# Moving the first unit's small layers within a two-unit network kernel on TensorE

## The chip, the cores and the metric

The kernel runs on one core of a Trainium2 chip. The metric is the device time of one execution in microseconds (us), as the median of several runs. Engines are named as in the profile: PE is TensorE's matmul row and PEld its weight loads, DVE is VectorE, ACT is ScalarE, POOL is GpSimd, SP is SyncE (the suffix q is an engine's own queue, which issues DMAs).

## The reference

```python
wp = wfts @ ft_w.T + ft_b            # 1024 x 5120 by 5120 x 257, the same weights for both
bp = bfts @ ft_w.T + ft_b
w, wpsqt = wp[:, :256], wp[:, 256:]
b, bpsqt = bp[:, :256], bp[:, 256:]
acc = stm * concat([w, b]) + (1 - stm) * concat([b, w])     # 1024 x 512
x = clip(acc, 0, 1)
x = clip(x @ l1_w.T + l1_b, 0, 1)    # l1: 512 -> 32
x = clip(x @ l2_w.T + l2_b, 0, 1)    # l2: 32 -> 32
x = x @ l3_w.T + l3_b                # l3: 32 -> 1
out = x + (wpsqt + bpsqt) * (stm - 0.5)                     # 1024 x 1
```

Nearly all arithmetic is the first product. Below, "psq" is the last column's part (wpsqt + bpsqt) * (stm - 0.5).

## The kernel before

The 1024 samples are two units (phases) of 512. Each unit takes 20 slots; a slot holds two tiles of 128 features for all 512 samples of both colours (1024 columns). The 40 slots run in order. The weights are split into a high and a low part (`w_hi`, `w_lo`), so a slot is 16 main products of 128x512: two tiles, two halves of the 256 outputs (`m`), two parts, two blocks of 256 samples. They add up in four PSUM banks per unit, banks 0 to 3 for the first, 4 to 7 for the second (`acc_bank`). In the last three slots (`BODY` = 37 and on) the order is turned, so that the banks of the second unit finish one after another: the end sets, each of which ends with an `end_set_done`.

Everything is ordered by hand, by tables of slot numbers and by semaphores:

- SP loads each slot into a ring of six buffers (`raw`). A buffer is free when its slot is cast, checked and added.
- The cast of a slot into `x_cast` (four buffers) is done by ScalarE for the odd slots from 5 on and slot 24, by VectorE for the other even ones. A cast waits for `main_done` of the slot four before it, and TensorE waits for the cast at the first product of the slot.
- VectorE also adds up the psq column, two instructions of 128x1024 for most slots (line 558).
- ScalarE checks the low bits of the inputs, a pair of slots at a time (line 482). VectorE sums the checks (`low_sum`, ahead of its work for slot 38), TensorE reduces the sum over the partitions ahead of slot 36 (`PE_FLAG`, line 775) and VectorE makes the flag of it behind slot 39. If the flag is set, a general branch computes everything again (`pe_general` and its like, run 2); with these inputs it isn't taken. TensorE, ScalarE, VectorE and SP read the flag.

When a unit's banks are full, ScalarE copies the black half (`act_black`) and VectorE mixes it with the white half by the side to move (`dve_mix`, five instructions, the last one clamps: `hidden0`). Then the small layers follow in float32, the samples in quarters of 128:

- `pe_psq` 4 matmuls (of the psq column), `pe_l1` 16 in all, `pe_l2` 4, `pe_l3` 4 for the first unit, 1 for the second. Each of them is two records in the trace.
- `dve_hidden1` and `dve_hidden2` clamp between the layers: two instructions for the first unit, one for the second.
- For the first unit (run 0) ScalarE adds the bias to y (line 530) and issues the output's DMA itself (line 532). For the second (run 1) VectorE writes `y_last` (line 687) and SP issues the DMA (line 456).

Before the change the first unit's parts stand at these places: mixes at slots 23 and 24 of VectorE, psq and l1 ahead of slot 25 of TensorE (`PE_LAYERS`), hidden1 at slot 29 of VectorE (`DVE_HIDDEN`), l2 behind the flag's product ahead of slot 36, hidden2 behind the flag, l3 behind the last main product. l1, l2 and y write banks 0, 2 and 1, which the first unit has left.

Of the kernel before, what the change touches and what calls it, by code (L numbers as in the profile page):

```python
# [73 lines left out]
DVE_DRAIN = 18  # L74
ACT_BLACK = (23, 24)
DVE_MIX = (23, 24)
DVE_HIDDEN = 29
PSQ_FIRST = 38
PE_LAYERS = 25
LAST_CHECKS = 37  # L80
LOW_SUM = 38
PE_FLAG = 36
# [39 lines left out]
def build(nc, slab, x_block, x_first, w_one, w_pairs, x, w, consts, stm, out):  # L122
    with ExitStack() as ctx:
# [55 lines left out]
        PSQ_BANKS = (6, 2)  # L179
        L1_BANK = bank[:, 0, 0:P]  # L180
        L2_BANK = bank[:, 2, 0:P]
        Y_BANK = bank[:, 1, 0:P]
        Y_ROWS = bank[0:QUARTERS, 3, P:2 * P]
        FLAG_AT = bank[0:1, 3, 0:1]
# [142 lines left out]
        def dve_hidden2(dve, run):  # L327
            dve.wait_ge(l2_done[run], 1)
            if run == 1:
                nc.vector.tensor_scalar(hidden2[:, :], L2_BANK, 0.0, 1.0, ALU.max, ALU.min).then_inc(hidden2_ready[run], 1)  # L330
            else:
                nc.vector.tensor_scalar(hidden2[:, :], L2_BANK, con[:, C_B + 1:C_B + 2], 0.0,
                                        ALU.add, ALU.max).then_inc(hidden_step[run], 1)
                dve.wait_ge(hidden_step[run], 2)
                nc.vector.tensor_scalar(hidden2[:, :], hidden2[:, :], 1.0, None, ALU.min).then_inc(hidden2_ready[run], 1)
# [5 lines left out]
        def quarter(q):  # L341
            return slice(q * HID, (q + 1) * HID)
# [29 lines left out]
        def pe_l2(pe, run):  # L372
            pe.wait_ge(hidden1_ready[run], 1)
            for q in range(QUARTERS):
                done = nc.tensor.matmul(L2_BANK[quarter(q), :], con[quarter(q), C_W2:C_W2 + HID],  # L375
                                        hidden1[quarter(q), :], start=(run != 1), stop=True, skip_group_check=True)
            done.then_inc(l2_done[run], 1)

# [156 lines left out]
        def _(dve):  # L535
# [78 lines left out]
            for s in range(FIRST, SLOTS):  # L614
                if FIRST < s < PER and s % CH_SLOTS == 0:
                    lo_part(s // CH_SLOTS)
                if s == DVE_DRAIN:
                    dve.wait_ge(psq_taken, PAIRS)
                    dve.wait_ge(psq_added, KS * psq_before(s) - 1)
                    dve_drain(dve, 0, psq_drained)  # L620
                    dve.wait_ge(psq_drained, 1)
                if s == PER:
                    dve.wait_ge(side_landed, 16)
                    dve.wait_ge(psq_added, KS * psq_before(s))
                    dve.wait_ge(psq_bias_ready, 1)
                    dve_psq_sum(dve, 0, 0)
                if s == DVE_HIDDEN:
                    dve_hidden1(dve, 0)
                if s == LOW_SUM:
                    dve.wait_ge(low_checked, SLOTS // 2)  # L630
                    nc.vector.reduce_sum(low_sum[:, :], low_sums[:, :], AXIS_X).then_inc(low_sum_ready, 1)
                if s < PSQ_FIRST and s not in ACT_CAST:
                    cast_slot(s)
                for m in range(MT):
                    if s == DVE_MIX[m]:
                        dve.wait_ge(main_done, PER)
                        dve_mix(dve, 0, m, 0, BLKS, 0, m)
                if s == PER:
                    dve.wait_ge(psq_ready[0], 1)
                if s not in PE_PSQ:  # L640
                    wait_landed(dve, s)
                    add_psq(s)
                if s >= PSQ_FIRST and s not in ACT_CAST:
                    cast_slot(s)

            dve.wait_ge(flag_sum_ready, 1)
            nc.vector.tensor_scalar(flag[:, :], FLAG_AT, 1.0, None, ALU.min).then_inc(flag_ready, 1)
            dve_hidden2(dve, 0)
            dve.wait_ge(flag_ready, 1)
            general = dve.value_load(flag[0:1, 0:1], min_val=0, max_val=1)  # L650
            with dve.If(general == 1):
                dve.wait_ge(psq_added, KS * psq_before(SLOTS))
                dve.wait_ge(end_set_done, MT)
                for phase in range(PHASES):
                    for b in [acc_bank(phase, 0, 0) + i for i in range(2 * MT)] + [
                            PSQ_BANKS[phase] + i for i in range(BLKS)]:
                        nc.vector.memset(bank[:, b, :], 0.0).then_inc(g_zeroed, 1)
                    nc.vector.memset(psq_acc[:, :, :], 0.0).then_inc(g_zeroed, 1)
                    with dve.Fori(0, NCH) as c:
                        dve.wait_ge(g_chunk_done, c + (NCH * phase + 1))  # L660
                        nc.vector.tensor_copy(psq_slow[:, :], con[:, bass.ds(c * KC + C_WP, KC)]).then_inc(g_psq_w_ready, 1)
                    dve.wait_ge(g_phase_done, phase + 1)
                    dve.wait_ge(g_zeroed, (2 * MT + BLKS + 1) * (phase + 1))
                    dve_drain(dve, phase, g_drained)
                    dve.wait_ge(g_drained, phase + 1)
                    if phase == 0:
                        dve_psq_sum(dve, 0, 2)
                        for m in range(MT):
                            dve_mix(dve, 0, m, 0, BLKS, 2, m)
                        dve_hidden1(dve, 2)  # L670
                        dve_hidden2(dve, 2)
                wait_cast(dve, SLOTS - 1)
                for s in range(BODY, SLOTS):
                    nc.vector.tensor_scalar(x_cast[:, s % CASTS], w_hi[:, 0:2 * KC, :], 0.0, None,
                                            ALU.mult).then_inc(g_cast_zeroed, 1)
                dve.wait_ge(g_cast_zeroed, SPREAD)
# [3 lines left out]
            for b in range(BLKS):  # L680
                for m in range(MT):
                    dve.wait_ge(end_set_done, MT * b + m + 1)
                    dve_mix(dve, 1, m, b, b + 1, 1, MT * b + m)
            dve_hidden1(dve, 1)
            dve_hidden2(dve, 1)
            dve.wait_ge(y_done[1], 1)
# [4 lines left out]
        def _(pe):  # L691
# [21 lines left out]
            def pe_general(pe):  # L713

                pe.sem_inc(g_chunk_done, 1)
                for phase in range(PHASES):
# [15 lines left out]
                    if phase == 0:  # L732
                        pe.wait_ge(hidden0_ready[2], MT)
                        pe_psq(pe, 2)
                        for m in range(MT):
                            last = pe_l1(pe, m, 0, BLKS, m == 0)
                        last.then_inc(l1_done[2], 1)
                        pe_l2(pe, 2)
                pe.wait_ge(hidden2_ready[2], 1)
                pe.wait_ge(g_cast_zeroed, SPREAD)  # L740

            some_w = nc.const_aps.tensor(1.0, [P, P], BF16)
# [25 lines left out]
            for s in range(2, BODY):  # L768
                if s in PE_PAIRS:
                    pe.wait_ge(psq_w_ready, 1)  # L770
                    for first in PE_PAIRS[s]:
                        psq_products(first)
                if s == PE_FLAG:
                    pe.wait_ge(low_sum_ready, 1)
                    nc.tensor.matmul(FLAG_AT, low_sum[:, :], ones[:, 0:1], start=True, stop=True,
                                     skip_group_check=True).then_inc(flag_sum_ready, 1)
                    pe_l2(pe, 0)
                if s == PER:
                    pe.wait_ge(psq_drained, 1)
                if s == PE_LAYERS:  # L780
                    pe.wait_ge(ones_set, 4)
                    pe.wait_ge(hidden0_ready[0], MT)
                    pe_psq(pe, 0)
                    for m in range(MT):
                        last = pe_l1(pe, m, 0, BLKS, m == 0)
                    last.then_inc(l1_done[0], 1)
                if s == CH_SLOTS:
                    pe.wait_ge(lo_first_ready, 3)
                elif s == CH_SLOTS + 1 or (s < PER and s % CH_SLOTS == 0):
                    pe.wait_ge(lo_ready, s // CH_SLOTS + 1)  # L790
                if s >= FIRST:
                    wait_cast(pe, s)
                for kk in range(KS):
                    if s < FIRST:
                        pe.wait_ge(cast_first_ready, FIRST_CASTS[KS * s + kk])
                    for m in range(MT):
                        for part in range(2):
                            for b in range(BLKS):
                                last = main_product(s, kk, m, part, b)
                last.then_inc(main_done, 1)  # L800

            for b in range(BLKS):
                for m in range(MT):
# [7 lines left out]
                    if (b, m) == (0, 1):  # L811
                        pe.wait_ge(flag_ready, 1)
                        general = pe.value_load(flag[0:1, 0:1], min_val=0, max_val=1)
                        with pe.If(general == 1):
                            pe_general(pe)
            pe_l3(pe, 0)
            pe_biases(pe)
            for m in range(MT):
                pe.wait_ge(hidden0_ready[1], m + 1)
# [2 lines left out]
            for m in range(MT):  # L822
                pe.wait_ge(hidden0_ready[1], MT + m + 1)
                last = pe_l1(pe, m, 1, BLKS, False)
            last.then_inc(l1_done[1], 1)
            pe_l2(pe, 1)
            pe_l3(pe, 1)

# [49 lines left out]
```

## Time and profile before

| | |
|---|---|
| runs, median (lowest to highest) | 166.85 us (165.88 to 167.91), 3 runs |
| profiled execution | 166.99 us, span 165.2 us |
| granted TensorE clock | 0.997 of full |
| PE, DVE, ACT busy | 158.8, 141.4, 122.6 us |
| DMA | 48.12 MB, nothing to load after about 132 us |

The span runs from the first to the last event of the profile. A time such as 100.07 is counted from its start. Where the timeline groups several instructions, its duration reaches from the first one's start to the last one's end, so for pipelined matmuls the distance between starts tells the rate. The end of a matmul is modelled.

### The profile page before, as it was taken

To read this page: it belongs to the slowest core of one execution; us is meant where nothing else is said; L and a number is where in the kernel's file an instruction comes from. 1 tells how busy PE (TensorE), PEld (TensorE's weight loads), DVE (VectorE), ACT (ScalarE), POOL (GpSimd) and SP (SyncE) were. 2 spreads that over 40 slices of the span, in tenths; PEclk is the share of its full clock that TensorE was granted. 3 is DMA by queue.
4 is the path that set the end of the run, shared out by engine and by line. 5 is a ranking of instruction groups with operands and counts; after the bars stand their busy time and mean duration, and the time that the engine had idled before them with its cause. 6 is when DMAs were issued, how large, how long until landed. Compare 5 with 4: busy or idle time off the path is not lost.

```text
span 165.2 us, 2087 instructions
## 1 busy us (share of the span) xinstructions
PE 158.8 (96%) x785; PEld 125.1 (76%) x785; DVE 141.4 (86%) x161; ACT 122.6 (74%) x80; POOL 1.7 (1%) x9
## 2 busy tenths in 40 slices
PE   8699999899999999999999999999999999998993
PEld 2478768688888886888888887888888888786871
DVE  0464797899995699999999999999999999977682
ACT  3238399699899999999999999979785996402110
POOL 4000000000000000000000000000000000000000
PEclk9999999999999999999999999999999999999998
DMA  5999999999999995999999572999999800000000
GB/s 163 386 410 410 422 359 424 424 410 406 431 416 419 423 413 167 405 430 419 423 423 417 238 260 60 413 375 331 351 331 333 355 0 0 2 0 4 4 0 0
DMA packets 8667, 48.12 MB, mean 291 GB/s; under 512 B 968, under 2 KB 1232, under 8 KB 4176
## 3 DMA queue, kind: packets, MB, share of 16 engines
q1 hardware_dynamic: 8648, 47.97, 73.5%
q8 instruction: 7, 0.11, 0.3%
q14 instruction: 4, 0.03, 0.1%
q10 hardware_dynamic: 8, 0.00, 0.0%
HBM read 47.97 MB, written 0.00 MB: 290 GB/s over the span
## 4 chain that ended last, share of the span: by engine, by line
PE 88%; DMA 8%; DVE 2%; SPq 1%; issue 1%
PE bank L694 84%; DMA raw<-x 4%; DMA raw<-x_first 3%; PE bank L366 2%; DVE x_cast L546 1%; PE bank L708 1%; PE bank L375 0%; PE bank L350 0%; DVE x_cast L590 0%; SPq L414 0%; PE bank L357 0%; SPq L416 0%; SPq L417 0%; PE bank L382 0%; PE bank L353 0%
## 5 line engine op out<-in xcount | busy, mean ns | idle before, releaser
L694 PE MATMUL bank<-x_cast,w_hi 128*128 128x512 f32 x320 | 101.3, 393 | 2.7 <-DVE x_cast L590 1.5
L694 PE MATMUL bank<-x_cast,w_lo 128*128 128x512 f32 x320 | 100.3, 389 | 0.0
L558 DVE SCALAR_TENSOR_TENSOR psq_acc<-raw,con,psq_acc 128x1024 f32<-128x1024 f32 x64 | 78.3, 1286 | 0.2 <-DMA raw<-x 0.2
L482 ACT ACTIVATE low_bits<-raw 128x4096 uint8<-128x4096 uint16 x20 | 72.3, 3613 | 1.4 <-DMA raw<-x 1.2
L694 PEld LDWEIGHTS bank<-x_cast,w_hi 128*128 128x128 f32 x320 | 59.3, 188 | 18.3 <-issue 5.2
L694 PEld LDWEIGHTS bank<-x_cast,w_lo 128*128 128x128 f32 x320 | 60.1, 188 | 12.6
L489 ACT CAST x_cast<-raw 128x2048 fp32r<-128x2048 f32 x19 | 36.3, 1908 | 10.6 <-PE bank L694 7.5
L546 DVE CAST x_cast<-raw 128x2048 fp32r<-128x2048 f32 x16 | 19.6, 1228 | 1.2 <-DMA raw<-x 1.1
L590 DVE CAST x_cast<-raw 128x1024 fp32r<-128x1024 f32 (+1 forms) x12 | 7.1, 601 | 8.1 <-DMA raw<-x_first 4.1
L538 DVE TENSOR_TENSOR w_lo<-raw,w_hi 128x1024 fp32r<-128x1024 f32 x8 | 9.8, 1225 | 4.6 <-ACT w_hi L473 4.6
L273 ACT ACTIVATE black<-bank,con 128x256 f32<-128x256 f32 (+1 forms) x6 | 3.3, 543 | 12.5 <-PE bank L694 12.5
L473 ACT CAST w_hi<-raw 128x1024 fp32r<-128x1024 f32 x8 | 8.4, 1044 | 2.9 <-DMA raw<-w 2.9
L493 ACT CAST w_hi<-raw 128x512 fp32r<-128x512 f32 (+1 forms) x5 | 2.7, 531 | 7.9 <-DMA raw<-w_pairs 5.3
L284 DVE SCALAR_TENSOR_TENSOR diff<-bank,con,black 128x256 f32<-128x256 f32 (+1 forms) x6 | 3.4, 572 | 2.6 <-ACT black L273 2.6
L565 DVE TENSOR_TENSOR w_lo<-raw,w_hi 128x512 fp32r<-128x512 f32 (+1 forms) x5 | 2.9, 583 | 1.7 <-ACT w_hi L493 1.7
L745 PE MATMUL bank<-const-bfloat16-1.0 128*128 128x512 bf16 x9 | 3.6, 578 | 0.8 <-PEq L872 0.8
L482 ACT ACTIVATION_READ_ACCUMULATOR low_bits<-raw 128x1 f32 x20 | 3.7, 187 | 0.0
L366 PE MATMUL bank<-hidden,con 128*32 128x128 f32 x64 | 3.4, 275 | 0.0
L292 DVE SCALAR_TENSOR_TENSOR hidden<-bank,con,diff 128x256 f32<-128x256 f32 (+1 forms) x6 | 3.4, 567 | 0.0
L306 DVE TENSOR_TENSOR psq_acc<-psq_acc 128x1024 f32<-128x1024 f32 x2 | 2.5, 1226 | 1.0 <-issue 0.9
L296 DVE TENSOR_SCALAR hidden<-hidden 128x512 f32<-128x512 f32 (+1 forms) x6 | 3.1, 516 | 0.2
L288 DVE TENSOR_TENSOR diff<-diff,side 128x256 f32<-128x256 f32 (+1 forms) x6 | 3.1, 515 | 0.2
(51 smaller groups left out, 29.5 us busy)
## 6 DMA issues: line engine op xcount, KB each, us to landing
raw<-x SPq DMA_DIRECT2D x35, 1024.0 KB, 8.1
raw<-x_first SPq DMA_DIRECT2D x9, 512.0 KB, 8.4
raw<-w SPq DMA_DIRECT2D x8, 512.0 KB, 9.6
raw<-w_pairs SPq DMA_DIRECT2D x3, 256.0 KB, 7.3
side<-stm SPq DMA_DIRECT2D x1, 512.0 KB, 12.2
raw<-slab SPq DMA_DIRECT2D x1, 384.0 KB, 3.3
raw<-x_block SPq DMA_DIRECT2D x1, 256.0 KB, 3.5
con<-consts SPq DMA_DIRECT2D x1, 249.0 KB, 8.6
```

The costliest lines, as they stand in the source:

```text
L284: nc.vector.scalar_tensor_tensor(by_block(diff[:, n0:n1]), white, bias, by_block(black[:, m, n0:n1]), ALU.add, ALU.subtract).then_inc(mix_ ...
L292: nc.vector.scalar_tensor_tensor(by_block(hidden0[:, MT + m, n0:n1]), white, bias, by_block(diff[:, n0:n1]), ALU.add, ALU.subtract).then_i ...
L366: done = nc.tensor.matmul(L1_BANK[quarter(q), :], con[:, C_W1 + i * HID:C_W1 + (i + 1) * HID], hidden0[:, i, q * P:(q + 1) * P], start=(be ...
L473: nc.scalar.copy(w_hi[:, c * KC:(c + 1) * KC, :], w_raw[:, w_place(c)]).then_inc(hi_ready, 1)
L482: nc.scalar.activation(low_bits[:, :, :], words.rearrange("p k (n h) -> p k n h", h=2)[:, :, :, 0], ACT.Copy, accum_out=low_sums[:, pair:p ...
L489: nc.scalar.copy(x_cast[:, s % CASTS], x_raw[:, s % RING]).then_inc(act_cast_ready, 1)
L538: nc.vector.tensor_tensor(w_lo[:, c * KC:(c + 1) * KC, :], w_raw[:, w_place(c)], w_hi[:, c * KC:(c + 1) * KC, :].bitcast(F32), ALU.subtrac ...
L546: nc.vector.tensor_copy(x_cast[:, s % CASTS], x_raw[:, s % RING]).then_inc(dve_cast_ready, 1)
L558: done = nc.vector.scalar_tensor_tensor(acc, x_raw[:, s % RING, kk], weight, acc, ALU.mult, ALU.add)
L590: nc.vector.tensor_copy(x_cast[:, s % CASTS, kk, cols], x_raw[:, s, kk, cols]).then_inc(cast_first_ready, 1)
L694: return nc.tensor.matmul(bank[:, acc_bank(s // PER, m, b), :], (w_hi, w_lo)[part][:, tile_place(k), m * P:(m + 1) * P], x_cast[:, s % CAS ...
L745: nc.tensor.matmul(WARM_BANK, some_w, some_x, start=True, stop=True)
```

## The change

The first unit's psq product and l1 move from ahead of slot 25 to slot 36, behind the flag's product. Its l2 moves from there to behind the last main product, where l3 stood, and writes bank 4 (the first bank of the second unit to be emptied) in place of bank 2. Its l3 moves behind the last l1 of the second unit. VectorE's hidden1 moves from slot 29 to behind the flag, its hidden2 from there to behind the last mix. ScalarE's y and its DMA wait for the later l3. The general branch loses its own l2 and hidden2, since these now come behind it.

```diff
-DVE_HIDDEN = 29
-PE_LAYERS = 25
...
+        L2_FIRST_BANK = bank[:, acc_bank(1, 0, 0), 0:P]
...
-                if s == DVE_HIDDEN:
-                    dve_hidden1(dve, 0)
...
             nc.vector.tensor_scalar(flag[:, :], FLAG_AT, 1.0, None, ALU.min).then_inc(flag_ready, 1)
-            dve_hidden2(dve, 0)
+            dve_hidden1(dve, 0)
...
                     dve_mix(dve, 1, m, b, b + 1, 1, MT * b + m)
+            dve_hidden2(dve, 0)
             dve_hidden1(dve, 1)
             dve_hidden2(dve, 1)
...
                                      skip_group_check=True).then_inc(flag_sum_ready, 1)
-                    pe_l2(pe, 0)
-                if s == PER:
-                    pe.wait_ge(psq_drained, 1)
-                if s == PE_LAYERS:
                     pe.wait_ge(ones_set, 4)
                     pe.wait_ge(hidden0_ready[0], MT)
                     pe_psq(pe, 0)
                     for m in range(MT):
                         last = pe_l1(pe, m, 0, BLKS, m == 0)
                     last.then_inc(l1_done[0], 1)
+                if s == PER:
+                    pe.wait_ge(psq_drained, 1)
...
-            pe_l3(pe, 0)
+            pe.wait_ge(hidden0_ready[1], 1)
+            pe_l2(pe, 0)
             pe_biases(pe)
...
             last.then_inc(l1_done[1], 1)
+            pe_l3(pe, 0)
             pe_l2(pe, 1)
             pe_l3(pe, 1)
```

TensorE ahead of slot 36, in the order of before (240 is ahead of slot 25, L353 is psq, L366 l1, L375 l2, L775 the flag's product, L694 main products):

```order
240 L353 MATMUL bank<-psq,pick 32x128 [waits psq_ready0,hidden0_ready0,ones_set]
241 L353 MATMUL bank<-psq,pick 32x128 x3
242 L366 MATMUL bank<-hidden,con 32x128 x16
243 L694 MATMUL bank<-x_cast,w_hi 128x512 [waits act_cast_ready]
...
342 L775 MATMUL bank<-ones,low_sum 1x1 [waits low_sum_ready]
343 L375 MATMUL bank<-hidden,con 32x128 [waits hidden1_ready0]
344 L375 MATMUL bank<-hidden,con 32x128 x3
```

and in the order of the changed kernel, where lines count from one to four fewer:

```order
339 L771 MATMUL bank<-ones,low_sum 1x1 [waits low_sum_ready]
340 L352 MATMUL bank<-psq,pick 32x128 [waits psq_ready0,hidden0_ready0,ones_set]
341 L352 MATMUL bank<-psq,pick 32x128 x3
342 L365 MATMUL bank<-hidden,con 32x128 x16
343 L691 MATMUL bank<-x_cast,w_hi 128x512 [waits dve_cast_ready]
```

The twenty matmuls of psq and l1 now stand in the stop with the flag's product; slot 25 has none ahead of it.

TensorE behind the last main product, before (L386 and L382 are l3, L357 and L359 the biases):

```order
454 L694 MATMUL bank<-x_cast,w_lo 128x512
455 L386 MATMUL bank<-hidden,con 32x128 [waits hidden2_ready0]
456 L386 MATMUL bank<-hidden,con 32x128 x3
457 L357 MATMUL bank<-ones,con 128x128
458 L359 MATMUL bank<-ones,con 128x128
...
467 L366 MATMUL bank<-hidden,con 32x128 [waits hidden0_ready1]
468 L366 MATMUL bank<-hidden,con 32x128 x3
469 L375 MATMUL bank<-hidden,con 32x128 [waits hidden1_ready1]
```

and in the changed kernel (L374 is l2, L385 l3):

```order
450 L691 MATMUL bank<-x_cast,w_lo 128x512
451 L374 MATMUL bank<-hidden,con 32x128 [waits hidden1_ready0,hidden0_ready1]
452 L374 MATMUL bank<-hidden,con 32x128 x3
453 L356 MATMUL bank<-ones,con 128x128
...
463 L365 MATMUL bank<-hidden,con 32x128 [waits hidden0_ready1]
464 L365 MATMUL bank<-hidden,con 32x128 x3
465 L385 MATMUL bank<-hidden,con 32x128 [waits hidden2_ready0]
466 L385 MATMUL bank<-hidden,con 32x128 x3
467 L374 MATMUL bank<-hidden,con 32x128 [waits hidden1_ready1]
```

The first unit's l2 has the place of its l3, and the l3 stands between the last l1 and the second unit's l2. On VectorE the changed kernel has, behind the last mix (L295 is its clamp, L319 and L329 are hidden1 and hidden2 of the second unit):

```order
196 L295 TENSOR_SCALAR hidden<-hidden 128x2x256 [waits mix_step1]
197 L331 TENSOR_SCALAR hidden<-bank,con 128x128 [waits l2_done0]
198 L334 TENSOR_SCALAR hidden<-hidden 128x128 [waits hidden_step0]
199 L319 TENSOR_SCALAR hidden<-bank 128x128 [waits l1_done1]
200 L329 TENSOR_SCALAR hidden<-bank 128x128 [waits l2_done1]
```

Rows 197 and 198 are the first unit's hidden2, now between the last clamp and the second unit's hidden1.

## Rows read from the trace of the kernel before

**Rows 1.** The page, busy time of TensorE and the chain of waits by line.
```profile
PE 158.8 (96%) x785; PEld 125.1 (76%) x785; DVE 141.4 (86%) x161; ACT 122.6 (74%) x80; POOL 1.7 (1%) x9
...
PE bank L694 84%; DMA raw<-x 4%; DMA raw<-x_first 3%; PE bank L366 2%; DVE x_cast L546 1%; PE bank L708 1%; PE bank L375 0%; PE bank L350 0%; DVE x_cast L590 0%; SPq L414 0%; PE bank L357 0%; SPq L416 0%; SPq L417 0%; PE bank L382 0%; PE bank L353 0%
```

**Rows 2.** Timeline at slot 25: start us, duration us, engine, line, operation, count.
```profile
100.07 0.61 PE L694 MATMUL bank<-x_cast,w_lo 128*128 128x512 f32 x2
...
100.62 0.43 PE L353 MATMUL bank<-psq,pick 128*32 128x128 f32 x8
...
101.85 0.73 PE L694 MATMUL bank<-x_cast,w_hi 128*128 128x512 f32 x2
...
102.42 0.62 PE L694 MATMUL bank<-x_cast,w_lo 128*128 128x512 f32 x2
```

**Rows 3.** Timeline at slot 36.
```profile
141.42 0.61 PE L694 MATMUL bank<-x_cast,w_lo 128*128 128x512 f32 x2
...
142.09 0.42 PE L375 MATMUL bank<-hidden,con 32*32 32x128 f32 x8
...
142.44 0.73 PE L694 MATMUL bank<-x_cast,w_hi 128*128 128x512 f32 x2
```

**Rows 4.** Timeline, VectorE's additions and its cast of slot 26.
```profile
98.10 4.87 DVE L558 SCALAR_TENSOR_TENSOR psq_acc<-raw,con,psq_acc 128x1024 f32<-128x1024 f32 x4
...
102.89 1.22 DVE L546 CAST x_cast<-raw 128x2048 fp32r<-128x2048 f32 x1
```

**Rows 5.** TensorE at the start of slot 26, and the chain's piece over slots 25 to 35.
```profile
105.61 0.62 PE L694 MATMUL bank<-x_cast,w_hi 128*128 128x512 f32 x2
...
101.92 40.12 PE bank L694 x176
```

**Rows 6.** Timeline of VectorE, the cast of slot 28 and the sum of the checks.
```profile
108.80 1.22 DVE L546 CAST x_cast<-raw 128x2048 fp32r<-128x2048 f32 x1
...
138.91 0.19 DVE L631 TENSOR_REDUCE low_sum<-low_sums 128x1 f32<-128x20 f32 x1
```

**Rows 7.** Timeline near the start, a product that waits for a cast of VectorE.
```profile
9.38 0.69 DVE L590 CAST x_cast<-raw 128x1024 fp32r<-128x1024 f32 x1
...
10.13 1.20 PE L694 MATMUL bank<-x_cast,w_hi 128*128 128x512 f32 x4
...
11.16 1.07 PE L694 MATMUL bank<-x_cast,w_lo 128*128 128x512 f32 x4
```

**Rows 8.** Timeline, VectorE behind the flag.
```profile
144.98 0.33 DVE L332 TENSOR_SCALAR hidden<-bank,con 128x128 f32<-128x128 f32 x1
...
145.34 0.23 DVE L335 TENSOR_SCALAR hidden<-hidden 128x128 f32<-128x128 f32 x1
```

**Rows 9.** Chain of waits behind the last main product: start us, us, what.
```profile
157.97 0.35 PE bank L386 x8
...
160.90 0.66 PE bank L366 x8
...
161.92 0.47 PE bank L375 x8
```

**Rows 10.** Timeline of the other engines behind the last main product.
```profile
158.39 0.37 ACT L530 ACTIVATE y<-bank,con 128x128 f32<-128x128 f32 x1
...
158.78 1.11 ACTq L532 DMA_DIRECT2D out<-y  x1
...
160.42 0.43 DVE L296 TENSOR_SCALAR hidden<-hidden 128x512 f32<-128x512 f32 x1
...
161.58 0.29 DVE L320 TENSOR_SCALAR hidden<-bank 128x128 f32<-128x128 f32 x1 [0.73 <-PE bank L366]
...
163.54 0.34 SPq L456 DMA_DIRECT2D out<-y_last  x1
```

**Rows 11.** Busy time by stretch: engines in turn, then granted clock, DMA share, GB/s.
```profile
160.00:160.10 0.10, 0.10 (x3) 0.09 (x1) 0.10 (x1) 0.00 (x0) 0.00 (x0) 1.00 0.06 15
...
164.30:164.40 0.10, 0.00 (x0) 0.00 (x0) 0.00 (x0) 0.00 (x0) 0.00 (x0) 0.50 0.08 21
```

More of the change, by code:

```diff
@@ L331, in dve_hidden2 @@
             else:
-                nc.vector.tensor_scalar(hidden2[:, :], L2_BANK, con[:, C_B + 1:C_B + 2], 0.0,
+                nc.vector.tensor_scalar(hidden2[:, :], L2_FIRST_BANK, con[:, C_B + 1:C_B + 2], 0.0,
                                         ALU.add, ALU.max).then_inc(hidden_step[run], 1)
@@ L374, in pe_l2 @@
             for q in range(QUARTERS):
-                done = nc.tensor.matmul(L2_BANK[quarter(q), :], con[quarter(q), C_W2:C_W2 + HID],
+                done = nc.tensor.matmul((L2_BANK if run == 1 else L2_FIRST_BANK)[quarter(q), :], con[quarter(q), C_W2:C_W2 + HID],
                                         hidden1[quarter(q), :], start=(run != 1), stop=True, skip_group_check=True)
@@ L670, in _ @@
                         dve_hidden1(dve, 2)
-                        dve_hidden2(dve, 2)
                 wait_cast(dve, SLOTS - 1)
@@ L737, in pe_general @@
                         last.then_inc(l1_done[2], 1)
-                        pe_l2(pe, 2)
-                pe.wait_ge(hidden2_ready[2], 1)
+                pe.wait_ge(hidden1_ready[2], 1)
                 pe.wait_ge(g_cast_zeroed, SPREAD)
```

## The prediction

> **What bounds the kernel now.** I read the page first. TensorE is busy 96% of the span, and 84% of the chain of waits are its main products [rows 1]. The next question is where TensorE does something else. Between slots 25 and 36 the chain is one piece, 176 main products in 40.12 us with no wait in it [rows 5], so each takes 0.228 us and a slot of 16 some 3.63 us. Every stop in that stream moves the end. Two such stops are touched: the one ahead of slot 25 and the one ahead of slot 36. The third place is the tail behind the last main product, where TensorE, VectorE and the output DMAs take turns. The profiled execution took 166.99 us with a span of 165.2, so 1.8 us lie around the span; it is 0.14 above the median of 166.85. I sum on the profiled execution and move the difference over to the median.
>
> **The stop ahead of slot 25 goes.** The last pair of main products starts at 100.07, and pairs start 0.45 apart, so the next would start at 100.52. It starts at 101.85, and the pair after it 0.57 later, not 0.45 [rows 2]. Gone are 1.33 + 0.12 = **1.45 us**. Of this, 1.23 (100.62 to 101.85) is the 40 records of the psq product and l1, and 0.22 is getting in and out: the small products start 0.10 after the time at which the next main product would have, and the first pair behind them is 0.12 longer.
>
> **The stop ahead of slot 36 grows.** Before: 141.42 + 0.45 = 141.87 is the time without it, 142.44 the real one [rows 3]; with the same 0.12 behind it, 0.69. The l2 products in it take 142.44 - 142.09 = 0.35 and leave. The psq product and l1 arrive at 1.23, the price that they have at slot 25. After: 0.69 - 0.35 + 1.23 = **1.57 us**. The two stops together fall from 1.45 + 0.69 = 2.14 to 1.57, a gain of **0.57 us**: the 0.35 of l2 and the 0.22 of one way in and out. The flag's product still waits only for the sum of the checks, done at 138.91 + 0.19 = 139.10 [rows 6]; TensorE would come at about 140.6, so no new wait. The psq and l1 inputs are older than slot 25.
>
> **What is late next: the cast of slot 26.** VectorE is not idle here: 4.87 us of additions started at 98.10, then the cast of slot 26 from 102.89 to 104.11 [rows 4]. Nothing in that row of work waits for TensorE, so it doesn't come earlier. Slot 26 starts at 105.61 now [rows 5], which is 1.50 behind the cast; 1.45 earlier it is 104.16, and the slack is 0.05. Near the start there is a product that does wait for a VectorE cast: the cast ends at 9.38 + 0.69 = 10.07, the product starts at 10.13, and the four products from there take 1.20 in place of 1.07 [rows 7]. By this the first product of slot 26 starts at 104.17, 0.01 late, and loses 0.12 to 0.13 in the restart: **0.13 us given back**. Bounds: 0 if the cast comes a hair sooner, 0.3 if later. Slot 28 is cast by 108.80 + 1.22 = 110.02 [rows 6] and starts two slots (7.25 us) after slot 26, at 111.5; from there the slack only grows, and VectorE loses the hidden1 pair at slot 29 as well. ScalarE's casts run ahead and wait for TensorE to free their buffers. So TensorE enters slot 36 1.32 earlier and leaves it 0.57 - 0.13 = 0.44 earlier.
>
> **VectorE behind the flag.** The two hidden1 instructions stand where the hidden2 pair stood (0.33 and 0.23 us [rows 8]); l1 of slot 36 ends near 142, the flag step comes near 144.4. No wait; nothing on the path.
>
> **Behind the last main product.** The first unit's l2 takes the place of its l3: same shape, eight records. In the chain that piece is 0.35 us [rows 9], and it stays 0.35: zero. Its wait for hidden1 and for the first hidden0 block of the second unit was met microseconds earlier. The bias products behind it keep their places. The last l1 (0.66 from 160.90) waits for the last mix, whose clamp ends at 160.42 + 0.43 = 160.85 [rows 9, 10]; unchanged.
>
> Then come the moved steps, times on the old clock. VectorE does the hidden2 pair right behind that clamp: 160.85 + 0.33 + 0.03 + 0.23 = 161.44. Its next work, hidden1 of the second unit, waited idle until 161.58 for l1 [rows 10], so 0.14 is left and the cover is TensorE's last l1. Without that cover the pair would cost its 0.59. TensorE starts l3 of the first unit at about 161.5, and its eight records issue within 0.15 to 0.35. The next, l2 of the second unit, starts at 161.92 when hidden1 is done [rows 9]. Slack 0.07 to 0.3: I take 0, with 0.35 as the other end (the whole l3 on the path). ScalarE's y follows l3, which ends near 161.9: 0.07 for the handover and 0.37 for the instruction (158.39 now), then the DMA issue from 162.4, which takes 1.11 us, to 163.5. The other output is issued by SP at 163.54 [rows 10]. The first output's data moved around 160.0 to 160.1, 1.3 us after its issue began; that of the last at 164.3 to 164.4, with the span closing 0.8 later [rows 11]. So the moved output has its data at 163.7 and is done by about 164.5, 0.7 ahead of the end. Zero again, with 0.3 as a bound (rival d).
>
> **Sum.** -1.45 + (1.57 - 0.69) + 0.13 + 0 + 0 = **-0.44 us**. Profiled: 166.99 - 0.44 = 166.55. On the median: 166.85 - 0.44 = **166.4 us**, 0.26% less. About 1% is what this measurement can tell from no change (the three runs before spread from 165.88 to 167.91).
>
> **The rivals.**
> (a) The slot 26 stall doesn't come, all else as above: -0.57, 166.3. For it: 0.05 of slack. Against: any product released by a semaphore near its time pays the restart.
> (b) Slower: the first unit's tail gets onto the path. The place is between the last l1 and l2 of the second unit. If VectorE's hidden2 pair (0.59) isn't hidden and l3 (0.35) stands before l2, and the output issued on ScalarE closes late (0.3), the tail grows by up to 1.24 against the 0.44 gained: +0.8, 167.65; with one of the three only, -0.1 to +0.15, 166.8 to 167.0. It decides as soon as the tail gives back more than 0.44. For it: slacks of 0.14 and 0.07. Against: each cover is there in a row, and they are partly the same 0.7 us in which TensorE and VectorE hand over.
> (c) The join does nothing, because something else paces slots 25 to 36: TensorE, 1.45 early, is held by casts or by DMA until slot 36 and gets nothing back. Then the stop at 36 costs 1.57 - 0.69 = 0.88 more and up to 1.45 isn't gained: +0.88, 167.7. Against: after slot 26 every cast has over 1.4 us of slack. For: one check of ScalarE and some casts there wait for DMA.
> (d) The moved output closes the span. Its issue ends at 162.4 + 1.11 = 163.5. SP's issue took 0.34, so it ended at 163.88, and the span closed 1.32 later; by that interval the moved output is done at 164.8, still 0.4 ahead. If its completion takes 2.0 us from there, it closes at 165.5, 0.3 late: -0.14 in all, 166.7. For it: the issue on ScalarE is three times as long as SP's, and nothing in the trace shows when that output was complete. Against: the data moved 0.2 us behind the end of that issue. The Trainium skill, "DMA: Bandwidth & Descriptors", section "Anatomy of one DMA", puts the fixed cost of a transfer at about 2.0 us, most of it the receipt of the write, fitted on another issue path than this one; the rows agree if it is counted from the start of the issue (164.4), and this rival is what it gives if it is counted from the end.
> (e) Clearly faster: a stop costs more than I see, with a loss in the unit after it; I know no row for it. To be 1% faster, 1.7 us, is beyond the whole 2.14 of both stops less the 1.23 that stays.
>
> **How the numbers follow.** Forecast 166.4 (between -0.6 and -0.25): 0.55, with (a) 0.15 in addition. (b) in its small form 0.10, in its large form 0.04. (c) 0.05. (d) 0.05. (e) or a chip that merely measures lower: 0.06. The mechanisms reach from 166.25 to 167.0 for nine tenths; the median of a few runs of this kernel moves by some 0.5 us beside that. So the range is 165.6 to 167.3. Faster by over 1% (below 165.2): 0.05. Slower by over 1% (above 168.5): 0.04. Within: 0.91.
>
> **What would show it.** In the profile after: main products of slot 24 run into slot 25 without a gap; one first product of a slot about 3.6 us later starts on a VectorE cast, with a restart; one stop of about 1.57 us ahead of slot 36 that holds flag, psq and l1; 32x32 products right behind the last main product and again between the last l1 and l2. The span from the last main product to the end, now 165.2 - 157.97 = 7.2 us, stays. I am wrong if that stretch grows by over 0.2, if TensorE waits at slot 26 for more than 0.3, or if any slot from 28 to 35 waits.

## The result, and the profile after

| | before | after |
|---|---|---|
| median of 20 runs each (us) | 166.47 (165.29 to 168.30) | 165.38 (164.66 to 167.10) |
| ratio | 1 | 0.994, 95% interval 0.9923 to 0.9956 |
| span of the profiled execution (us) | 165.2 | 163.9 |

The kernel is faster by 0.6%, 1.0 us (0.7 to 1.3 by the interval). The forecast was a gain of 0.44 us and a median of 166.4, in a range from 165.6 to 167.3; the median of 165.38 lies below that range.

Spans hide part of this: the first product of slot 20 starts anywhere between 81.1 and 83.8 us in the profiles of this study, whatever the kernel. So I compare from that product to the end of the span. It is 165.19 - 82.39 = 82.80 us before and 163.93 - 82.40 = 81.54 after (from unrounded times), 1.26 less. One profile of the study, that of cast_26_again, is of an execution of the slower state (167.01 us, granted clock 0.990); from slot 20 on it takes as long as its twin cast_26_early. The steps, in the order of the prediction:

Timeline of the changed kernel at slot 26 (start us, duration us, engine, line, operation; in brackets the idle time ahead of it and its releaser). L691 is the main product, L545 VectorE's cast.

```profile
102.88 1.22 DVE L545 CAST x_cast<-raw 128x2048 fp32r<-128x2048 f32 x1
...
103.70 0.61 PE L691 MATMUL bank<-x_cast,w_lo 128*128 128x512 f32 x2
...
104.15 0.30 PEld L691 LDWEIGHTS bank<-x_cast,w_hi 128*128 128x128 f32 x2 [0.25 <-DVE x_cast L545]
104.16 0.72 PE L691 MATMUL bank<-x_cast,w_hi 128*128 128x512 f32 x2
...
104.72 0.63 PE L691 MATMUL bank<-x_cast,w_lo 128*128 128x512 f32 x2
```

The cast ends at 104.10, as before to 0.01 [rows 4]. Slot 25 ran without a stop, so slot 26 would start at 103.70 + 0.45 = 104.15; it starts at 104.16, and only its weight load (the row PEld) has waited. The next pair comes 0.56 later, not 0.45: 0.11 us lost.

The stop ahead of slot 36, same view (L771 the flag's product, L352 psq, L365 l1; compare [rows 3] and [rows 2]):

```profile
140.10 0.61 PE L691 MATMUL bank<-x_cast,w_lo 128*128 128x512 f32 x2
...
140.65 0.16 PE L771 MATMUL bank<-ones,low_sum 128*1 128x1 f32 x1
...
140.66 0.30 PE L352 MATMUL bank<-psq,pick 128*32 128x128 f32 x2
...
140.90 1.05 PE L365 MATMUL bank<-hidden,con 128*32 128x128 f32 x32
...
141.89 0.72 PE L691 MATMUL bank<-x_cast,w_hi 128*128 128x512 f32 x2
...
142.45 0.63 PE L691 MATMUL bank<-x_cast,w_lo 128*128 128x512 f32 x2
```

From 140.55, when the next main product was due, to 141.89 it is 1.34, with the restart 1.45. The psq products start 0.01 behind the flag's. Before, the l2 products started 0.12 behind it (142.09 in [rows 3]):

```profile
141.97 0.19 PE L775 MATMUL bank<-ones,low_sum 128*1 128x1 f32 x2
```

So the flag's product, which took 0.12 of the stop before, now adds nothing to it.

Behind slot 36 the two kernels differ where nothing was moved. The chain of waits of the kernel before, and then of the changed one (start us, us, what):

```profile
142.51 9.29 PE bank L694 x40
151.79 0.42 issue
152.22 5.75 PE bank L694 x24
```

```profile
141.96 14.75 PE bank L691 x64
156.70 0.35 PE bank L374 x8
```

Before, 40 products, then idle time, then 24. After, all 64 in one piece. The place of the gap is the branch that TensorE takes around `pe_general`. In the timeline of before the product ahead of the gap starts at 151.41 and the next at 152.22, 0.81 in place of 0.23, with 0.11 more in the restart: 0.69 us. The branch's own row, of before and of after:

```profile
L814 PEldq COMPARE_BRANCH  x1: 3722/3722/3722, 148.4 to 148.4; - x1
```

```profile
L808 PEldq COMPARE_BRANCH  x1: 368/368/368, 147.9 to 147.9; - x1
```

The queue's branch takes 3.72 us before and 0.37 after (the three durations are ns, minimum, median and maximum of the one instruction). It starts 2.97 us ahead of the last product issued before it, so a short one is hidden and a long one isn't.

The tail in the timeline of the changed kernel (L331 and L334 hidden2 of the first unit, L319 hidden1 of the second, L385 l3 of the first, L374 l2 of the second; compare [rows 9, 10]):

```profile
159.15 0.43 DVE L295 TENSOR_SCALAR hidden<-hidden 128x512 f32<-128x512 f32 x1
...
159.50 0.34 DVE L331 TENSOR_SCALAR hidden<-bank,con 128x128 f32<-128x128 f32 x1
...
159.87 0.23 DVE L334 TENSOR_SCALAR hidden<-hidden 128x128 f32<-128x128 f32 x1
...
160.19 0.42 PE L385 MATMUL bank<-hidden,con 32*32 32x128 f32 x8
160.31 0.29 DVE L319 TENSOR_SCALAR hidden<-bank 128x128 f32<-128x128 f32 x1 [0.21 <-PE bank L365]
...
160.66 0.42 PE L374 MATMUL bank<-hidden,con 32*32 32x128 f32 x8
160.68 0.37 ACT L529 ACTIVATE y<-bank,con 128x128 f32<-128x128 f32 x1 [3.47 <-PE bank L385]
161.08 1.11 ACTq L531 DMA_DIRECT2D out<-y  x1
...
162.28 0.34 SPq L455 DMA_DIRECT2D out<-y_last  x1
```

The hidden2 pair ends at 160.10, VectorE then still waits 0.21 for l1, and hidden1 starts 1.16 behind the start of the clamp, as before (161.58 - 160.42). l3 stands in time in which TensorE waited. The output's issue on ScalarE ends at 162.19, ahead of SP's. From the last main product's start to the end of the span it is 7.61 before and 7.62 after. (The prediction's 7.2 is counted from the first l3 product of the chain, 165.19 - 157.97 = 7.22; from the l2 product in its place it is now 163.93 - 156.70 = 7.23.)

The sum of the steps: slot 25 -1.44, slot 36 +0.76 (1.45 - 0.69), slot 26 +0.11, branch -0.69, tail 0. Together -1.26, the whole difference.

### The profile page after: what moved, and what is told of

Read it like the earlier page. It is cut to its first block, busy times and chain, and to the rows that moved or that the text cites. A ratio compares the mean times of both kernels' runs of the same rounds, so it can differ in the third digit from the quotient of the medians.

```text
span 163.9 us, 2088 instructions
## 1 busy us (share of the span) xinstructions
PE 159.3 (97%) x785; PEld 125.7 (77%) x785; DVE 141.5 (86%) x161; ACT 122.5 (75%) x80; POOL 1.7 (1%) x9
## 4 chain that ended last, share of the span: by engine, by line
PE 88%; DMA 8%; DVE 1%; SPq 1%; issue 0%
PE bank L691 84%; DMA raw<-x 4%; DMA raw<-x_first 3%; PE bank L365 2%; DVE x_cast L545 1%; PE bank L705 1%; PE bank L374 0%; PE bank L349 0%; DVE x_cast L589 0%; SPq L413 0%; PE bank L356 0%; SPq L415 0%; SPq L416 0%; PE bank L381 0%; PE bank L385 0%
## 5 line engine op out<-in xcount | busy, mean ns | idle before, releaser
L691 PE MATMUL bank<-x_cast,w_hi 128*128 128x512 f32 x320 | 101.7, 394 | 1.3 <-DVE x_cast L589 0.7
L691 PE MATMUL bank<-x_cast,w_lo 128*128 128x512 f32 x320 | 100.7, 391 | 0.0
L691 PEld LDWEIGHTS bank<-x_cast,w_hi 128*128 128x128 f32 x320 | 59.7, 189 | 16.8 <-issue 3.5
L691 PEld LDWEIGHTS bank<-x_cast,w_lo 128*128 128x128 f32 x320 | 60.3, 189 | 12.8
L545 DVE CAST x_cast<-raw 128x2048 fp32r<-128x2048 f32 x16 | 19.6, 1227 | 1.1 <-DMA raw<-x 1.1
L365 PE MATMUL bank<-hidden,con 128*32 128x128 f32 x64 | 3.4, 275 | 0.0
L295 DVE TENSOR_SCALAR hidden<-hidden 128x512 f32<-128x512 f32 (+1 forms) x6 | 3.1, 515 | 0.2
```

The costliest lines, as they stand in the source:

```text
L365: done = nc.tensor.matmul(L1_BANK[quarter(q), :], con[:, C_W1 + i * HID:C_W1 + (i + 1) * HID], hidden0[:, i, q * P:(q + 1) * P], start=(be ...
L545: nc.vector.tensor_copy(x_cast[:, s % CASTS], x_raw[:, s % RING]).then_inc(dve_cast_ready, 1)
L691: return nc.tensor.matmul(bank[:, acc_bank(s // PER, m, b), :], (w_hi, w_lo)[part][:, tile_place(k), m * P:(m + 1) * P], x_cast[:, s % CAS ...
```

## The experiments

The question was what took the branch's 0.69 us away: the moved work, chance, or the code's layout. Instructions are counted in TensorE's compiled program, weight loads included; that program isn't printed here, but the differences between the kernels follow from the edits, and ahead of the branch the traces hold 1426 records of TensorE before and 1411 after. Before, the branch is instruction 1446 and lands at 1755. The change takes l2's 16 instructions (a float32 matmul is four) from ahead of the branch and another 16 from the general branch behind it, so it jumps from 1430 to 1723.

**short_general.** The kernel before, where only the skipped code is shorter (the general branch leaves out its l2 and hidden2):

```diff
                         last.then_inc(l1_done[2], 1)
-                        pe_l2(pe, 2)
-                pe.wait_ge(hidden2_ready[2], 1)
+                pe.wait_ge(hidden1_ready[2], 1)
...
                         dve_hidden1(dve, 2)
-                        dve_hidden2(dve, 2)
```

> The kernel before, with only the general branch (not taken) made shorter: TensorE's l2 of run 2 (4 matmuls, 16 instructions with their weight loads) and VectorE's hidden2 of run 2 are left out. Theory C (code): the 0.42 us of idle ahead of the first product behind the skipped branch in the kernel before, 0.70 us with the restart, comes from where the jump lands or how far it goes, and it is the part of the gain that my sum missed; then the idle goes here too, with nothing moved: about -0.7 us, ratio 0.996. Rival N (chance): the idle is there in some executions of either kernel and absent in others; then this kernel equals the kernel before, ratio 1.000 within 0.002, on average. Rival M (moved work): the idle went because of the moved layers; then it stays here, ratio 1.000.

Measured: 165.71 us, ratio 0.9976 (0.9952 to 1.0000). Its branch and its chain:

```profile
L812 PEldq COMPARE_BRANCH  x1: 367/367/367, 147.2 to 147.2; - x1
```

```profile
141.24 14.73 PE bank L693 x64
```

No idle time, with no layer moved: rival M falls. From slot 20 to the end it is 82.07 us, 0.73 less than before. The timing alone would not show it: its interval reaches 1.0000.

**padded_general.** The changed kernel with code added that isn't run:

```diff
                         last.then_inc(l1_done[2], 1)
+                        for q in range(QUARTERS):
+                            nc.tensor.matmul(L2_FIRST_BANK[quarter(q), :], con[quarter(q), C_W2:C_W2 + HID],
+                                             con[quarter(q), 0:P], start=True, stop=True, skip_group_check=True)
```

> The changed kernel with four matmuls put back into TensorE's general branch, which isn't taken. The jump is as long as in the kernel before, and it lands 16 instructions earlier in the program than there. Theory C by the length of the jump: the idle of about 0.4 us behind the branch is back, 0.7 us of the gain is lost: ratio to before 0.997 to 0.998. Theory C by the place of the landing alone: could go either way, as short_general does, since both land at the same instruction. Rivals N and M: like the changed kernel, ratio 0.994.

Measured: 165.32 us, ratio 0.9932 (0.9906 to 0.9959); branch 0.37 us, slot 20 to the end 81.55. The jump is 309 instructions long, as before, and free. So the length isn't what counts.

**layers_25.** The changed kernel with psq and l1 back ahead of slot 25:

```diff
                                      skip_group_check=True).then_inc(flag_sum_ready, 1)
+                if s == PER:
+                    pe.wait_ge(psq_drained, 1)
+                if s == 25:
                     pe.wait_ge(ones_set, 4)
                     pe.wait_ge(hidden0_ready[0], MT)
...
                         last = pe_l1(pe, m, 0, BLKS, m == 0)
                     last.then_inc(l1_done[0], 1)
-                if s == PER:
-                    pe.wait_ge(psq_drained, 1)
```

> The changed kernel with psq and l1 of the first unit back ahead of slot 25; l2, l3, hidden1 and hidden2 stay where the change put them. The stop at slot 25 costs 1.45 again, the one at slot 36 only the flag's product (about 0.34), the cast of slot 26 has its 1.50 of slack, and the code has the same length and places as in the changed kernel. My sum: stops 1.79 in place of 1.45 + 0.11 stall in the changed kernel, so about +0.2 us over the changed kernel, and if the idle behind the branch stays away, about -1.05 us against before (ratio 0.994 to 0.995). If the join were what removed that idle, it is back: -0.35, ratio 0.998.

Measured: 165.33 us, ratio 0.9946 (0.9928 to 0.9965). The branch is free, and slot 20 to the end is 81.75: 0.21 more than the changed kernel, as expected. The stop at slot 25 is 1.44 again, and the flag's product alone costs 0.33 at slot 36. The timing can't tell that 0.21 from nothing. By the profile joining the stops is worth this much; the rest of what the moves give is l2 leaving the stream.

**cast_26_early**, and **cast_26_again** with more runs. VectorE casts slot 26 ahead of its additions of slot 25:

```diff
-                if s < PSQ_FIRST and s not in ACT_CAST:
+                if s < PSQ_FIRST and s not in ACT_CAST and s != 26:
                     cast_slot(s)
...
+                if s == 25:
+                    cast_slot(26)
                 if s not in PE_PSQ:
```

> The changed kernel with VectorE's cast of slot 26 ahead of its two additions of slot 25. By the step on slot 26 in the prediction, the cast ends at about 101.7 in place of 104.1, TensorE doesn't wait at slot 26 and the restart of 0.11 to 0.13 us is gone: -0.1 us against the changed kernel. Rival: the additions of slot 25 end 1.2 us later, so the load into their buffer starts later, and a check or a cast that waits for that load gives it back: 0 or more.

> cast_26_early once more, with more runs. By the profile it is 0.14 us faster than the changed kernel from slot 20 to the end, so a ratio about 0.001 below that of after_again; by its first timing it would be 0.004 below.

Measured: 164.98 us, ratio 0.9900 (0.9872 to 0.9928), then 164.83 us, ratio 0.9913 (0.9880 to 0.9945). Beside the second stood the changed kernel itself, with 0.9910. Slot 20 to the end is 81.40 in both profiles, 0.14 less than the changed kernel's 81.54. The step exists in the profile with its predicted size, and the timings don't resolve it. It is the fastest version by the profile; against the changed kernel it is not shown faster by time.

**before_again.** The kernel before, unedited.

> The kernel before itself, once more, to see whether the idle behind the skipped branch is in every execution. Its jump goes from TensorE's instruction 1446 over 309 instructions to 1755. Theory C (place of the landing in the program, from 1755 on late, up to 1739 free): idle of about 0.4 us and a restart again in the profile, ratio 1.000. Rival N (chance): no idle in this profile, as in the four profiles of other kernels so far, ratio 1.000.

Measured: 166.53 us, ratio 1.0028 (0.9996 to 1.0059). Branch and chain:

```profile
L814 PEldq COMPARE_BRANCH  x1: 3782/3782/3782, 148.3 to 148.3; - x1
```

```profile
142.39 9.29 PE bank L694 x40
151.68 0.48 issue
152.16 5.74 PE bank L694 x24
```

The idle time is there again.

**after_pad8, after_pad12, after_pad6, before_pad4.** More dead code in the general branch, as in padded_general, with 8, 12 or 6 matmuls in the changed kernel and 4 in the kernel before.

```diff
                         last.then_inc(l1_done[2], 1)
+                        for q in range(8):
+                            nc.tensor.matmul(L2_FIRST_BANK[quarter(q % QUARTERS), :], con[quarter(q % QUARTERS), C_W2:C_W2 + HID],
+                                             con[quarter(q % QUARTERS), 0:P], start=True, stop=True, skip_group_check=True)
```

> The changed kernel with eight matmuls added to the general branch that isn't taken, so that the jump lands at instruction 1755 like that of the kernel before (from 1430, 325 instructions on). Theory C: idle of about 0.4 us behind the branch, 0.7 us lost, ratio to before 0.997 to 0.998 (the stops' 0.44 alone). Rival N: no idle, or only by chance; ratio 0.994 as the changed kernel.

> As after_pad8 with twelve matmuls, so that the jump lands at instruction 1771. Theory C: the idle as well, if everything from about 1755 on is late; if the cost belongs to a landing just ahead of the end of a piece of code that is fetched at once, it may be gone again. Rival N: ratio 0.994.

> The kernel before with four matmuls added to its general branch: the jump from 1446 lands at 1771. Theory C: idle as in the kernel before or gone, the same way as after_pad12; ratio 1.000 or 0.996. Rival N: ratio 1.000 and the idle in the profile by chance only.

> The changed kernel with six matmuls added to the general branch: the jump lands at instruction 1747, between 1739 (free in two profiles) and 1755 (late in three). Theory C, one boundary in the code: either 0.37 us for the branch or 3.5 to 3.8 us, nothing between. A rival that the cost grows with the landing gives something between.

Measured: after_pad8 166.02 us, 0.9979 (0.9946 to 1.0012); after_pad12 165.62 us, 0.9943 (0.9911 to 0.9975); before_pad4 166.29 us, 1.0006 (0.9974 to 1.0038); after_pad6 a single execution, 165.16 us. The ratio of after_pad8 is the one expected of a late landing. That of after_pad12 isn't: its branch is as late, and 0.997 to 0.998 was to be expected, but 0.9943 is the ratio of the changed kernel. The timings don't settle this question; the profiles do. The chain of after_pad8, and the branches of after_pad8 and after_pad6:

```profile
142.01 9.31 PE bank L691 x40
151.32 0.32 issue
151.64 5.75 PE bank L691 x24
```

```profile
L811 PEldq COMPARE_BRANCH  x1: 3622/3622/3622, 148.0 to 148.0; - x1
```

```profile
L811 PEldq COMPARE_BRANCH  x1: 367/367/367, 147.3 to 147.3; - x1
```

**after_again.** The changed kernel, unedited.

> The changed kernel once more, to stand beside cast_26_again on the same chip. Ratio to before 0.994 to 0.995; the branch takes about 0.37 us (landing at 1723) and the products behind it follow without idle time.

Measured: 164.86 us, ratio 0.9910 (0.9878 to 0.9942), lower than the 0.994 to 0.995 expected, of which the interval just reaches the first; branch 0.37 us, slot 20 to the end 81.52.

All profiles together, by where the branch lands:

| kernel | branch at | lands at | branch us | start to start across it | slot 20 to end |
|---|---|---|---|---|---|
| after, after_again | 1430 | 1723 | 0.37, 0.37 | 0.23, 0.23 | 81.54, 81.52 |
| layers_25 | 1430 | 1723 | 0.37 | 0.23 | 81.75 |
| cast_26_early, cast_26_again | 1430 | 1723 | 0.37, 0.37 | 0.23, 0.23 | 81.40, 81.40 |
| short_general | 1446 | 1739 | 0.37 | 0.23 | 82.07 |
| padded_general | 1430 | 1739 | 0.37 | 0.23 | 81.55 |
| after_pad6 | 1430 | 1747 | 0.37 | 0.23 | 81.40 |
| before, before_again | 1446 | 1755 | 3.72, 3.78 | 0.81, 0.87 | 82.80, 82.86 |
| after_pad8 | 1430 | 1755 | 3.62 | 0.71 | 82.27 |
| before_pad4 | 1446 | 1771 | 3.48 | 0.57 | 82.57 |
| after_pad12 | 1430 | 1771 | 3.78 | 0.87 | 82.22 |

There is one step, between 1747 and 1755, and nothing between 0.37 and 3.48 us. In every late case the start-to-start time is the branch's duration less 2.91, so the gap is what sticks out of the queue's lead over the array. Neither chance nor the moved work explains this split: all eight profiles with a landing up to 1747 are free and all five from 1755 on are late, with the layers moved or not.

The page's DMA queues show the pieces (packets, MB, share of the 16 engines), the same row in both kernels:

```profile
q8 instruction: 7, 0.11, 0.3%
```

Seven transfers of 16 KB. One of them starts 0.94 to 0.95 us behind the branch's start in the five late profiles and 1.02 to 1.04 in the eight free ones. The late branches follow that transfer (ns, counted from the branch's start):

| late profile | transfer starts | takes | ends | branch ends | from the transfer's end to the branch's |
|---|---|---|---|---|---|
| before | 945 | 1279 | 2224 | 3722 | 1498 |
| before_again | 949 | 1332 | 2281 | 3782 | 1501 |
| after_pad8 | 946 | 1184 | 2130 | 3622 | 1492 |
| before_pad4 | 948 | 1027 | 1975 | 3482 | 1507 |
| after_pad12 | 947 | 1332 | 2279 | 3779 | 1500 |

The transfer takes 1.03 to 1.33 us, and the branch follows it with 1.50 to the last 0.01 each time. So the spread of the late branches, 3.48 to 3.78, is the spread of this transfer. The free branches are over after 0.37 us, before their transfer begins. What fills the 1.50 us no run shows.

The Trainium skill states this mechanism, in "Runtime: NRT & Kernel Launch", section "Instruction fetch mechanics": prefetch is sequential in blocks of 16 KiB, and a taken branch whose target lies outside the current window of two pages stalls for the fetch of its page. These profiles agree: each late branch ends 1.50 us behind the end of a transfer of 16 KB that began after the branch had started. By the same section a block is 256 instructions, and from that comes an estimate of the edges: with one between 1747 and 1755, the edge before it lies between 1492 and 1499. A branch at 1430 or 1446 is in the piece ahead of that, a landing up to 1747 in the next piece, one from 1755 on in the one after the next. No run put the branch itself across an edge; that the window moves with it isn't shown.

## Why the prediction was wrong

**What bounds the kernel**: right. Every term that mattered was a stop in TensorE's stream.

**The stop ahead of slot 25**: forecast -1.45, measured -1.44. **The stop ahead of slot 36**: forecast 1.57, measured 1.45. The term missed that the psq products start together with the flag's. I had added the flag's 0.12 as if it came in turn, as it did ahead of l2. Why psq (tiles of 128 x 32 in the rows) starts with the flag's product (128 x 1) and l2 (32 x 32) started behind it is open: neither needs its result.

**The cast of slot 26**: forecast +0.13 with the first product 0.01 late, measured +0.11 and 0.01 late. cast_26_early takes 0.14 away by ending that cast earlier, with no later wait; its rival falls. The slack of 0.05 is as thin as it looked. In the six profiles of the joined kernels without the early cast the step cost 0.12, 0.12 and 0.14 over the first seven products of slot 26 (after, after_again, padded_general), 0.22 in after_pad8, where the first product was 0.09 late, and 0.04 in after_pad12, where the cast ended 0.14 ahead of it. In after_pad6 the cast ended 0.46 ahead, there was no wait, and slot 20 to the end is 81.40, as in cast_26_early. That is rival (a), in one execution of six.

**Behind the flag and the tail**: forecast zero for all four moved steps, measured 0.01. The hidden2 pair had 0.21 of slack, I had said 0.14; rivals (b) and (d) fall by the tail's 7.62 us, rival (c) by the unbroken stream of slots 27 to 35.

**The step that failed is the sum itself**, the paragraph "Sum": it has no term for the branch, 0.69 us. I took all code between slot 36 and the last main product as untouched and its idle time as a constant. The chain of the kernel before showed 0.42 us of "issue" there, and the branch's row 3.72 us against the fraction of a microsecond that its neighbours take. The diff showed that the general branch lost an l2, and I read that as dead code. It was worth more than all the moved work: -0.69 against -0.57. Rival (e) said that no row was known for a larger gain. This was the row, and the bound given there (both stops) was a bound on the wrong thing.

Moved work and layout can be told apart at equal landings. At 1739 the moves give 82.07 - 81.55 = 0.52 us. In the late pairs the branch itself differs between executions; with the excess of its start-to-start over 0.23 taken out, before and after_pad8 give 82.22 - 81.79 = 0.43, before_pad4 and after_pad12 82.22 - 81.58 = 0.64. The two differ mostly by the step at slot 26, 0.22 in after_pad8 and 0.04 in after_pad12. The corrected forecast for the moves is 0.44 + 0.12 = 0.56.

Timings are too coarse for these parts. At 1739 the ratios are 0.9976 without the moves and 0.9932 with them, 0.4% apart, and their intervals overlap a little; the medians (165.71 and 165.32) are 0.2% apart. For the layout there are 0.9976 of short_general, with an interval up to 1.0000, and 0.9979 and 0.9943 of the late after_pad8 and after_pad12 against 0.9940 of the changed kernel. So for the layout the weight lies on the profiles.

The number missed for a second reason: the forecast was counted from a median of three runs, 166.85, and the kernel before has a median of 166.47 in 20. Of the 1.03 us between the forecast (166.41 before rounding) and the measured 165.38, 0.38 is this start, and 0.65 is gain that the sum lacked. Counted from 166.47 the sum would have given 166.03.

## What to carry to other kernels

Dead code is not free of time: where an engine jumps over it, its length sets where the jump lands, and here a landing from instruction 1755 on cost the queue 3.5 to 3.8 us, of which 0.45 to 0.75 us reached the end of the kernel. Before calling a stretch untouched, read the rows of its branches and every "issue" gap in the chain, and count what the diff removes ahead of and inside a skipped branch. When two small groups on TensorE don't depend on each other, don't simply add their times: the psq products started 0.01 us behind the flag's, the l2 products 0.12 behind it. Give such a term both values as bounds.

## What the runs showed of the hardware

- A branch of TensorE's queue took 0.367 to 0.368 us when it landed up to instruction 1747 and 3.48 to 3.78 us when it landed at 1755 or 1771. Between after_pad6 (1747) and after_pad8 (1755) eight instructions cost 0.48 us of idle time and 0.11 of restart; over the five late profiles it is 0.45 to 0.75.
- A late branch ended 1.49 to 1.51 us behind the end of a transfer of 16 KB that began 0.94 to 0.95 us behind the branch's start, and the next product started 0.06 us behind the branch's end.
- The queue reached the branch 2.97 us ahead of the start of the last product issued before it in every profile, so this much of such a stall is hidden.
- Where a weight load that had waited for a cast began only 0.01 us ahead of its product (after), 0.11 us were lost in the restart even though the array itself was late by 0.01 alone. Where it began 0.09 ahead (after_pad12), 0.02 was lost there, and where the cast was done earlier (after_pad6), nothing.
